# Working by query tile behind the attention heads

### What does this kernel compute?

```python
x = x + attn_a(layernorm(x))   # 2048 tokens, 16 heads of 8, RoPE, softmax over all keys, then @ Wp + bp
x = x + ffn(layernorm(x))
x = x + attn_b(layernorm(x))
x = x + ffn(layernorm(x))

def ffn(x):
    x_prev = x shifted by one token (the first is 0)
    xr = mu_r * x + (1 - mu_r) * x_prev
    xk = mu_k * x + (1 - mu_k) * x_prev
    return sigmoid(xr @ W_r.T) * (relu(xk @ W_k.T) ** 2 @ W_v.T)

def attn_b(x):                  # attention over the 16 heads of one token
    q, k, v = split(x @ W_qkv + b_qkv)                  # each (tokens, 16, 8)
    p = softmax(einsum("shd,sgd->shg", q, k) / sqrt(8))
    return einsum("shg,sgd->shd", p, v) @ W_out + b_out
```

### Which lines change?

Behind the heads each step is done for query tile 0 and then for tile 1, with a PSUM bank of its own for each tile and a count of each semaphore by tile. TensorE puts the old x (with the output bias) into the bank of the projection by a product with the identity, and the projection adds onto it; the layer norm reads that bank. VectorE copies the turned rows of the feed-forward layers, ScalarE those of the attention. The square root's table is loaded ahead of the last copy of the heads' accumulator, and the halo row's steps have other places in the lists. The qkv bias is a product of the identity with the rows that hold the bias in every partition. The output is stored by tile. Filler matmuls have other counts.

The lines that the change takes out stand in the code above; of them the diff below keeps those of the constants, the store, the Pool engine and the order of the head attention. The functions halo_stats and halo_normal are only moved.

```diff
-WARM = (5, (6, 3), (0, 4), 3, (6, 3))
-WARM_COPY = 2
+WARM_HEADS, WARM_PROJECTED, WARM_TURN, WARM_BIASED, WARM_CONTEXT = 3, (2, 5), 1, 2, 1
+X_BANKS = (4, 6)
...
+        def x_bank(t):
+            return bank(X_BANKS[t], 0, P)
+        def turn_bank(t):
+            return bank(t, 0, P)
+        def gate_bank(t, a=0, b=P):
+            return bank(2 + t, a, b)
+        def nth(layer, t):
+            return QT * (layer - 1) + t + 1
...
-            sp.wait_ge(x_new, 4)
-            sp.dma_start(out.rearrange("(n p) d -> p n d", p=P), xa[:]).then_inc(stored, 16)
-            sp.wait_ge(stored, 16)
+            for t in range(QT):
+                sp.wait_ge(x_new, nth(2, t))
+                sp.dma_start(out[t * P:(t + 1) * P, :], xa[:, t, :]).then_inc(stored, 16)
+            sp.wait_ge(stored, QT * 16)
...
-            pool.wait_ge(x_new, 2)
-            pool.wait_ge(xh_new, 2)
-            pool.wait_ge(xn2_ready, 2)
-            pool.wait_ge(xnh_ready, 2)
-            pool.tensor_tensor(xa[:], xa[:], late(BOUT_ROW).unsqueeze(1).to_broadcast([P, QT, P]), ALU.add)
-            pool.tensor_tensor(xh[0:1], xh[0:1], late(BOUT_ROW)[0:1], ALU.add).then_inc(xb_ready, 1)
...
+            pool.wait_ge(xh_new, 2)
+            pool.wait_ge(xnh_ready, 2)
+            pool.tensor_tensor(xh[0:1], xh[0:1], late(BOUT_ROW)[0:1], ALU.add).then_inc(xb_ready, 1)
...
+                if o == ("pv", PAIRS - 1, GROUPS - 1):
+                    preload(2, ACT.Sqrt)
+                    deviation_halo(1)
                 if o[0] == "pv" and o[2] == GROUPS - 1:
                     copy_acc(o[1])
...
+            def deviation2(layer, t):
+                act.wait_ge(var2_ready, nth(layer, t))
+                act.activation(std2[:, t:t + 1], mv2[:, t, 1:2], ACT.Sqrt, bias=eps[:]).then_inc(std2_ready, 1)
+            def copy_xT(t):
+                act.wait_ge(rows_turned, nth(3, t))
+                act.copy(xT[:, OWN0 + t * P:OWN0 + (t + 1) * P], turn_bank(t)).then_inc(xT2_ready, 1)
...
+            copy_xTh(1)
+            for t in range(QT):
+                act.wait_ge(rows_turned, nth(1, t))
+                act.activation(attnT[:, HALO + t * P:HALO + (t + 1) * P], turn_bank(t), ACT.Identity,
+                               bias=col(BV)).then_inc(rows_copied, 1)
...
+                for t in range(QT):
+                    cs = slice(a if t == 0 else HALO + t * P, HALO + (t + 1) * P)
+                    act.wait_ge(key_ready, nth(f + 1, t))
+                    act.activation(relu[:, cs], psum[:, t, cs], ACT.Relu).then_inc(relu_ready, 1)
                 if f == 0:
                     act.wait_ge(rh_ready, 1)
                     act.activation(gate_h[:], psum[0:1, 5, 0:P], ACT.Tanh, scale=0.5).then_inc(gateh_ready, 1)
+                for t in range(QT):
+                    act.wait_ge(r_ready, nth(f + 1, t))
+                    act.activation(gate[:, t, :], gate_bank(t), ACT.Tanh, scale=0.5).then_inc(gate_ready, 1)
...
+            for t in range(QT):
+                deviation2(1, t)
             preload(3, ACT.Tanh)
             mix(0)
             preload(4, ACT.Sqrt)
+            for t in range(QT):
+                deviation2(2, t)
+            for t in range(QT):
+                copy_xT(t)
+            for t in range(QT):
+                act.wait_ge(qkv_ready, t + 1)
+                act.copy(q_sb[:, t, :], gate_bank(t)).then_inc(q_copied, 1)
+                act.copy(kv_sb[:, t], gate_bank(t, P, 3 * P).rearrange("p (k n) -> p k n", k=2)[:, :, P - POOL_COLS:]
+                         ).then_inc(kv_copied, 1)
             deviation_halo(2)
             copy_xTh(2)
             preload(5, ACT.Exp)
             act.wait_ge(qkv_ready, QT + 1)
...
             act.wait_ge(t_pe, T_TURNED)
             act.copy(t_ctxT[:], bank(5, 0, 1)).then_inc(t_act, 1)
             deviation_halo(3)
+            for t in range(QT):
+                act.wait_ge(rows_turned, nth(4, t))
+                act.copy(ctxT[:, t * P:(t + 1) * P], turn_bank(t)).then_inc(rows_copied, 1)
+            for t in range(QT):
+                deviation2(3, t)
             preload(7, ACT.Tanh)
             copy_xTh(3)
             mix(1)
...
+            def moments(layer, t, x_of):
+                dve.bn_stats(stats2[:, t, :], x_of).then_inc(stats2_done, 1)
+                dve.wait_ge(stats2_done, nth(layer, t))
+                dve.bn_aggr(mv2[:, t, :], stats2[:, t, :]).then_inc(var2_ready, 1)
+            def normal(layer, t, x_of):
+                dve.wait_ge(std2_ready, nth(layer, t))
+                dve.reciprocal(rstd2[:, t:t + 1], std2[:, t:t + 1]).then_inc(rstd2_ready, 1)
+                dve.wait_ge(rstd2_ready, nth(layer, t))
+                dve.tensor_scalar(xn2[:, t, :], x_of, mv2[:, t, 0:1], rstd2[:, t:t + 1], ALU.subtract,
+                                  ALU.mult).then_inc(xn2_ready, 1)
+            def copy_xT(f, t):
+                dve.wait_ge(rows_turned, nth(2 if f == 0 else 5, t))
+                dve.tensor_copy(xT[:, OWN0 + t * P:OWN0 + (t + 1) * P], turn_bank(t)).then_inc(xT_ready, 1)
+            def act2_part(f, t):
+                a = 0 if f == 0 else HALO
+                cs = slice(a if t == 0 else HALO + t * P, HALO + (t + 1) * P)
+                dve.wait_ge(relu_ready, nth(f + 1, t))
+                dve.tensor_tensor(act2[:, cs], psum[:, t, cs], relu[:, cs], ALU.mult).then_inc(act2_ready, 1)
+            def mix_in(f, t):
+                dve.wait_ge(val_ready, nth(f + 1, t))
+                dve.wait_ge(gate_ready, nth(f + 1, t))
+                dve.scalar_tensor_tensor(out=mixed[:, t, :], in0=gate[:, t, :], scalar=1.0,
+                                         in1=turn_bank(t), op0=ALU.add, op1=ALU.mult).then_inc(mixed_ready, 1)
+                dve.wait_ge(mixed_ready, nth(f + 1, t))
+                dve.scalar_tensor_tensor(out=xa[:, t, :], in0=mixed[:, t, :], scalar=0.5, in1=x_bank(t), op0=ALU.mult,
+                                         op1=ALU.add).then_inc(x_new, 1)
+            def first_half(f):
+                layer = 1 if f == 0 else 3
                 for t in range(QT):
+                    dve.wait_ge(proj_ready, nth(f + 1, t))
+                    moments(layer, t, x_bank(t))
+                if f == 1:
+                    halo_normal(3)
                 for t in range(QT):
+                    normal(layer, t, x_bank(t))
                 for t in range(QT):
+                    copy_xT(f, t)
+                for t in range(QT):
+                    act2_part(f, t)
...
+            first_half(0)
+            for t in range(QT):
+                mix_in(0, t)
+                dve.wait_ge(x_new, nth(1, t))
+                moments(2, t, xa[:, t, :])
+            for t in range(QT):
+                normal(2, t, xa[:, t, :])
+            mix_halo()
             halo_stats(2)
...
                                   h_rsum[:, t, :].unsqueeze(2).to_broadcast([P, H, HD]), ALU.mult).then_inc(ctx_ready, 1)
             qk_products(0)
+            halo_normal(2)
...
             v_rest(1)
             head_quotients(0)
             head_quotients(1)
-            divide_ctx(0)
-            divide_ctx(1)
             dve.wait_ge(xb_ready, 2)
             dve.wait_ge(t_pe, T_PROJECTED)
             dve.tensor_tensor(xh[0:1], psum[0:1, 5, 0:P], xh[0:1], ALU.add).then_inc(xh_new, 1)
             halo_stats(3)
-            project(2)
-            layer_norm(3, lambda: halo_normal(3))
-            mix(1)
+            divide_ctx(0)
+            divide_ctx(1)
...
+            def take_x(t, last):
+                return pe.matmul(x_bank(t), ident, xa[:, t, :], start=True, stop=last)
+            def project(n, t, srcT, w):
+                pe.wait_ge(rows_copied, nth(n, t))
+                pe.matmul(x_bank(t), srcT, w, start=False, stop=True).then_inc(proj_ready, 1)
             def keep_warm(n):
                 for _ in range(n):
                     pe.matmul(bank(7), kst[0:ALL_ROWS, 1, 0:P], kst[0:ALL_ROWS, 1, 0:CHUNK], start=True, stop=True)
...
+            def key(f, t):
+                a = (0 if f == 0 else HALO) if t == 0 else HALO + t * P
+                b = HALO + (t + 1) * P
+                if t == 0:
+                    pe.wait_ge(xTh_ready, 1 if f == 0 else 3)
+                pe.wait_ge(xT_ready, nth(f + 1, t))
+                pe.matmul(bank(t, a, b), w_mu[:, 2, :], xT[:, 1 + a:1 + b], start=True, stop=False)
+                pe.matmul(bank(t, a, b), w_mu[:, 3, :], xT[:, a:b], start=False, stop=True).then_inc(key_ready, 1)
+            def receptance(at, n, to):
+                for k in range(2):
+                    last = pe.matmul(to, xT[:, at - k:at - k + n], w_mu[:, k, :], start=(k == 0), stop=(k == 1))
+                return last
+            def value(f, t):
+                at = HALO + t * P
+                pe.wait_ge(act2_ready, nth(f + 1, t))
+                pe.matmul(turn_bank(t), act2[:, at:at + P], late(WVAL_T), start=True,
+                          stop=True).then_inc(val_ready, 1)
```

(153 more changed lines are left out.)

77 lines of the change are left out of this document (8 added, 69 removed).

### What did one profiled run look like?

How to read it: one execution, slowest core, us unless ns; L and a number is a source line. 1 busy time by engine, 2 the same in 40 slices (tenths; PEclk the granted TensorE clock), 3 DMA queues, 4 the chain that set the end, 5 groups by cost and what they waited for, 6 DMA issues and landing times.

```text
span 169.9 us, 3646 instructions; the slowest of 8 cores (168.1 to 169.9 us)
## 1 busy us (share of the span) xinstructions
PE 153.5 (90%) x1333; PEld 70.9 (42%) x1333; DVE 124.9 (74%) x226; ACT 116.9 (69%) x248; POOL 67.4 (40%) x148
## 2 busy tenths in 40 slices
PE   7989879879999999999999999998888897988982
PEld 2345545423333334343333333332333654577551
DVE  6668947899979797979978989975005276999432
ACT  3359585468999897997998989989856546132160
POOL 8536967824413451374356530202100007176000
PEclk9999978999999999999999999999999999999999
DMA  4998015554334444220222110000000000000001
GB/s 129 242 308 257 18 46 139 108 57 74 56 58 70 70 91 170 23 23 9 18 27 23 15 15 0 4 2 0 4 0 0 4 0 0 0 0 0 4 0 31
DMA packets 5652, 8.90 MB, mean 52 GB/s; under 512 B 1966, under 2 KB 3136, under 8 KB 5632
## 3 DMA queue, kind: packets, MB, share of 16 engines
q1 hardware_dynamic: 3636, 7.09, 16.4%
q0 software_dynamic: 1568, 1.38, 6.9%
q10 hardware_dynamic: 432, 0.20, 0.5%
HBM read 5.59 MB, written 0.33 MB: 35 GB/s over the span
## 4 chain that ended last, share of the span: by engine, by line
PE 58%; ACT 14%; DVE 13%; DMA 4%; issue 4%; POOL 4%; SPq 0%; DVEq 0%; ACTq 0%; POOLq 0%
PE psum L1419 17%; PE psum L1402 10%; PE psum L1366 10%; ACT probs L764 6%; DMA x<-in_x 4%; ACT L626 2%; DVE mpart L981 2%; PE psum L1384 2%; PE psum L1428 2%; PE psum L1240 2%; PE psum L1587 2%; DVE probs L1121 1%; POOL k_parts L456 1%; POOL probs L452 1%; PE psum L1493 1%
## 5 line engine op out<-in xcount | busy, mean ns | idle before, releaser
L981 DVE TENSOR_REDUCE mpart<-psum 128x1 f32<-128x1024 f32 x64 | 75.8, 1218 | 7.3 <-PE psum L1366 6.9
L764 ACT ACTIVATE probs<-psum 128x512 f32<-128x512 f32 x128 | 69.6, 597 | 8.9 <-PE psum L1402 6.4
L1419 PE MATMUL psum<-probs,v 128*32 128x256 f32 x512 | 40.0, 390 | 0.0
L1402 PE MATMUL psum<-qmx,kst 50*128 50x256 bf16 x256 | 25.0, 270 | 1.4 <-ACT probs L764 0.5
L1366 PE MATMUL psum<-kst,qst 50*128 50x512 bf16 x128 | 24.8, 390 | 0.3 <-ACT kst L669 0.2
L375 POOL DMA_DIRECT2D kst<-k_parts x42 | 24.4, 589 | 0.3 <-POOL k_parts L456 0.3
L507 POOL CAST nmax_p<-nmax 128x4 bf16<-128x4 f32 x16 | 3.2, 201 | 47.3 <-DVE nmax L988 47.3
L1366 PEld LDWEIGHTS psum<-kst,qst 50*128 50x128 bf16 x128 | 6.0, 93 | 25.2 <-issue 22.5
L1419 PEld LDWEIGHTS psum<-probs,v 128*32 128x32 f32 x512 | 10.8, 108 | 12.4 <-issue 10.7
L1402 PEld LDWEIGHTS psum<-qmx,kst 50*128 50x128 bf16 x256 | 9.7, 93 | 12.1 <-ACT probs L764 5.9
L626 ACT ACT_TABLE_LOAD x8 | 10.3, 1283 | 2.2 <-issue 2.1
(11 more groups left out here) (211 smaller groups left out, 212.3 us busy)
## 6 DMA issues: line engine op xcount, KB each, us to landing
probs<-in_trig SPq DMA_DIRECT2D x4, 512.0 KB, 10.6
x<-in_x SPq DMA_DIRECT2D x4, 256.0 KB, 6.3
w_late<-in_w_late SPq DMA_DIRECT2D x1, 832.0 KB, 4.3
kst<-k_parts POOLq DMA_DIRECT2D x14, 48.0 KB, 2.7
kst<-k_parts SPq DMA_DIRECT2D x14, 48.0 KB
kst<-k_parts POOLq DMA_DIRECT2D x14, 32.0 KB, 2.7
kst<-k_parts SPq DMA_DIRECT2D x14, 32.0 KB
qst<-q_scratch SPq DMA_DIRECT2D x2, 168.0 KB
```

The lines of the kernel that those rows point to most:

```text
L764: act.activation(probs[:, (h // 2) % 2, h % 2, KT_ITEM * g:KT_ITEM * (g + 1), :].rearrange("p t n -> p (t n)"), bank(n % SLOTS), ACT.Exp, ...
L981: dve.tensor_reduce(mpart[:, h % 2, r % QT, r // QT:r // QT + 1], max_banks(i), AX_X, ALU.max).then_inc(max_taken, 1)
L1402: last = pe.matmul(bank((first + half) % SLOTS)[:, k * OWN:(k + 1) * OWN], kst[a:b, h, t * P:(t + 1) * P], qmx[a:b, h % 2, :], start=True, ...
L1419: last = pe.matmul(acc_strips(pair)[STRIP * s:STRIP * (s + 1), :], v32[:, t, 2 * pair + e, :], probs[:, pair % 2, e, t, :], start=(it == 0 ...
```

### How fast was the old version?

| | before |
|---|---|
| median time of 2 runs (lowest to highest) | 171.93 us (171.44 to 172.42) |
| the profiled execution: time, span of its slowest core | 171.93 us, 169.9 us |
| busy in that span: TensorE, VectorE, ScalarE, GpSimd | 90%, 74%, 69%, 40% |
| granted TensorE clock of the eight cores | 0.990 to 1.000 |
| last exponential of the heads ends | 125.35 us |
| first query-key products of the attention over one token's heads start | 142.00 us |
| last sum into x ends | 167.64 us |

### What happened to the run time?

New time over old: 1.0062, so slower.

The changed kernel takes 173.13 us (median of 43 runs, 172.07 to 186.65); the kernel before took 171.96 us in the runs beside it (42 runs, 171.14 to 184.44). The ratio is 1.0062, with a 95% interval of 1.0047 to 1.0078: slower, by 0.6%. One run of each kernel lies far up (184.44 and 186.65 us); in the second, four cores ran at a granted clock of 0.81 to 0.82, and the ratio leaves such runs out.

A forecast was written before the change was run, and what follows sets the result against it. It took the hops of one chain of short operations between TensorE, ScalarE and VectorE, not busy time, to bound the 44 us behind the last exponentials. Sum: 1.0 - 4.3 + 2.4 - 2.1 = -3.0 us, giving 168.9 us, range 166.6 to 171.2.

The forecast's parts named there:

- The late row itself: Head attention: the halo row comes some 3.3 us later, in-order VectorE waits for it before the first value products; 2.4 us lost.
- TensorE's clock: TensorE's granted clock, 0.99 in the kernel before, was taken to hold with fewer filler products.
- the strongest way to slower: Behind the heads: fillers cut, clock at its lower level, fp32 products double, about 174 us; slower by over 2%: 0.05.
- Heads' end: Last exponential to accumulator's copy: the square root's table load and halo deviation now stand between; 1.0 us lost.
- Gates and projection: Accumulator's copy to query-key products: halves overlap, the old x add goes; products 4.3 us earlier gross, 3.3 net.
- Tail: Halo update out of the way, old x in the bank, halves overlap: 1.5 us gained at square root, 0.6 at last sum.
- Two stores: Output: two stores in place of one should change little.

### Why was the prediction wrong?

**The outcome and its cause.** The prediction was 168.9 us, 3.0 us less than before; measured were 173.13 us, 1.17 us more than the 171.96 us beside it. The main cause is the new order of the halo row's steps (deviation, normalisation, turn and projection) in the attention over one token's heads. With the old order of these alone put back, and everything else of the change kept, the kernel took 168.69 us, 1.6% less than before where the change as made is 0.6% slower. That order cost three times:

1. *The late row itself.* The projection of the halo row was moved behind tile 1's first four slices on TensorE. The Pool engine's row product waits for it, VectorE's sum of the halo query waits for that, and VectorE works in order, so tile 0's value products waited too. Predicted: 2.4 us lost. Measured: 9.09 us between the first query-key and the first value products where there were 7.24, 1.85 us lost; with the old order it was 7.11. The mechanism held and the size was near.
2. *The fold behind the Pool engine.* This is the step that failed. The prediction priced the late halo row by VectorE's wait for it and put nothing behind the first value products, so VectorE's fold of these (the sum of their two halves, both in SBUF) stood in the sum at its old duration, 0.83 us. It took 2.43 us on all eight cores, and the second tile's value products started 5.52 us behind the first's instead of 4.04, 1.48 us lost. The Pool engine (GpSimd), late with its sums for tile 0 behind the halo row, started its next product 0.03 us ahead of the fold instead of 0.12 us, and three Pool instructions went through before the fold was done. With a wait that holds the Pool engine back until the fold has ended, the fold took 0.69 us and the kernel 169.56 us. The Trainium skill, page "SBUF — State Buffer", section "Who interferes with whom", says that a VectorE instruction with two SBUF inputs and a GpSimd instruction that reads SBUF exclude each other, and that issue order decides who blocks. The traces agree that the two exclude each other (fold 0.69 us alone, 2.43 us beside the Pool engine; Pool product 1.14 us with the fold left waiting, 1.60 us where the fold got in). The wait was longer than one Pool instruction, though: three of them ran through before the fold was done. Why the fold was not let in between them, and why 0.09 us in the start goes with so much, is open.
3. *TensorE's clock.* The fold kept TensorE idle for 2.35 us, after an idle stretch of 1.62 us only 2.05 us of work earlier. Behind it the granted clock fell to the lower level of 1.2 GHz (0.50 in 154 to 156 us on core 3) on five of eight cores, and these needed 9.14 to 9.46 us to the last square root where the other three needed 7.87. The prediction took the clock to hold, which failed too, and gave its fall only as the strongest way to slower, 174 us, for the reason that fillers were cut. The clock did fall and the time did come near that, but by another way: with the fold freed and no filler added, no core fell at this place. Only the fall in the last stage, on cores 3 and 7 (below), fits the reason given. With fillers put into the waits and the fold left as it was, all cores kept the clock in the last two stages and the kernel took 170.75 us, about 1.9 us less by the ratios to the kernel before (0.9949 and 1.0062). The Trainium skill, page "TensorE: Matmul & The Clock Gate", section "What's actually happening", says the throttled state is the default and activity releases it, with the two levels 1.2 and 2.4 GHz; the rows agree, at 0.50 and 1.00.

With the fold freed, or with the clock held by fillers, the kernel ran at 169.56 or 170.75 us, both within the predicted range of 166.6 to 171.2 us; so the sizes missed below would not alone have taken it out.

**The other terms.**

- *Heads' end: 1.0 us lost.* Measured 0.79 us (the accumulator's copy starts 1.61 us behind the last exponential for 0.82). Right. A table load of 1.28 us, hidden behind the projection before, stands in the path now.
- *Gates and projection: 3.3 us gained net at the query-key products.* Measured 2.26 us, or 3.05 us without the loss at the heads' end where 4.3 were counted. The mechanism was right, the size too large by 1.25 us. Which item of the count was too large was not tested. The rows show one reason why halves gain less than they seem to: half an operation takes more than half the time. ScalarE's copy of half the turned rows took 0.27 us where the whole took 0.37, VectorE's products into x 0.29 us for each half where the whole took 0.42.
- *Tail: 2.1 us gained.* At the upper clock measured 0.82 us to the last square root and 0.19 us behind it, 1.0 us. The halo row's context product and its column stand ahead of the last value sums on TensorE now, so part of what left VectorE's list came back in TensorE's: 0.87 us pass there between tile 1's first value sums and its last ones, and the last ones end 5.34 us behind the start of the second tile's value products, 4.58 before (core 4 of both). On two cores the last stage took 6.76 us at the lower clock for 5.67 before, a loss of 1.1 us in that stage. TensorE is idle there from 161.03 to 162.15 us on core 3, since the halo row's turn now stands ahead of the fillers. With four fillers ahead of that turn no core was slow in the last stage, in the profiled executions of both kernels that had them.
- *Two stores: little.* The span ends 2.04 us behind the last sum (core 3) where it ended 2.26 behind it (core 4 before). Right.

**The sum again.** At the upper clock the path from the last exponential to the last sum is 42.35 us against 42.29 before, where 39.3 were predicted. Of these 3.1 us the fold is 1.5, the gates and the projection 1.25 and the tail 1.1; the two losses, predicted 0.8 us too large together, take 0.8 off. The clock's fall adds 1.3 to 2.6 us to the path of the cores where it happens. The spans of the slowest cores differ by less (170.8 and 169.9 us), since the slowest core before left the heads at 125.35 us and core 3 here at 123.85. With the halo row's order put back the path is 39.0 us (123.53 to 162.55 on core 1 of that run): the rest of the change gains 3.3 us, and the halo row's order takes them back. That this kernel's 168.69 us lie so near the predicted 168.9 is luck: the prediction counted 2.4 us lost that this kernel does not lose, and 2.3 us of gains that did not come.

### What carries over to other kernels?

Price a side chain (here one halo row) by where the in-order engines wait for it, and follow every engine that it delays: the wait for the row itself cost 1.85 us, the Pool engine's lateness 1.5 us at the fold, and the clock, which fell behind that fold and once more in the tail, about 1.9 us. Where VectorE adds two SBUF tensors while GpSimd works in SBUF, do not count on one duration (0.69, 0.83 and 2.43 us were measured for the same fold); a wait that lets the VectorE instruction go first shortened it here by 1.7 us and lengthened no later stage. Put fillers where TensorE really waits, ahead of the semaphore, and read the granted clock of every core, since the slowest core sets the time and cores of one execution differ.

### What did the runs show that was not expected?

- A shift of 0.09 us in the relative start of two instructions (Pool product 0.12 or 0.03 us ahead of the fold) went with a fold of 0.83 or 2.43 us, the same on all eight cores of an execution. Both came back in the experiments: 2.44 us with only fillers added, 0.83 us with only the old order.
- The same program, with the same waits to within 0.02 us, let the clock fall on five cores and not on three, and the fall behind the last square root hit cores 3 and 7 where the one before it had hit 0, 1, 3, 5 and 6. A fall costs 1.27 to 1.6 us in the first place and 1.28 us in the second.
